# Count stage of a graph network: pairs of 9-node slices built by VectorE alone, records gathered once

### What is the reference?

```python
def _sage_conv(x, src, dst, W_neigh, W_self, b):
    msg = x[src]
    summed = jax.ops.segment_sum(msg, dst, num_segments=N_NODES)
    deg = jax.ops.segment_sum(jnp.ones((src.shape[0],), x.dtype), dst, num_segments=N_NODES)
    mean = summed / jnp.maximum(deg, 1.0)[:, None]
    return x @ W_self + mean @ W_neigh + b
...
    h = xi[dst] + xj[src] + b_pre
    mean = jax.ops.segment_sum(h, dst, N) / degc
    mean_sq = jax.ops.segment_sum(h * h, dst, N) / degc
    mx = jax.ops.segment_max(h, dst, N)
    mn = jax.ops.segment_min(h, dst, N)
...
```

### What does the change do?

A block has 14 slices of 9 destinations instead of eight of 16, each with a window of 3 x 128 records. They are taken in pairs, so a block has seven pieces; a piece has one `hot_s` instruction of 750 elements and six `hot_c` instructions of 226, all on VectorE, and six matmuls of 225 columns. GpSimd builds none. The records of all 350 slices are fetched ahead by three indirect DMAs, one slice's whole window to a partition, and TensorE turns them (nine transposes for each of the three; the first nine stand before the first block, the others in it), from where VectorE takes codes, lows and heavy marks. The per-block window loads by SyncE are gone. ScalarE makes the counts in five pieces, and TensorE's sums wait for one piece at a time. VectorE's loop over the blocks is unrolled.

```diff
-SLICE = 16
-PER_BLOCK = P // SLICE
-WT = 5
-POOL_WT = 1
+SLICE = 9
+PER_BLOCK = 14
+PIECES = PER_BLOCK // 2
+SPAN = PER_BLOCK * SLICE
+WT = 3
...
+COLS = -(-NT * PER_BLOCK // P)
...
@@ SyncE @@
-            with sp.Fori(0, NT) as b:
-                sp.wait_ge(windows_read, b * 3 + 3)
-                for j in range(PER_BLOCK):
...
@@ ScalarE @@
+            def finish_part(b, slot, q):
+
+                if q == 0:
+                    act.wait_ge(picks_made, b + 1)
                 a = A[:, slot].rearrange("p a d -> p (a d)")
-                nc.scalar.activation(a, a, ACT.Abs, bias=half_down, scale=1.0).then_inc(counts_made, 1)
...
+                piece = a[:, q * GT * P:(q + 1) * GT * P]
+                nc.scalar.activation(piece, piece, ACT.Abs, bias=half_down, scale=1.0).then_inc(counts_made, 1)
...
+                if q == NG - 1:
+                    act.wait_ge(counts_made, b * NG + NG)
+                    act.dma_start(counts_v[:, bass.ds(b, 1), :].rearrange("p b q -> p (b q)"), a)\
+                        .then_inc(a_stored[slot], 16)
...
                 act.wait_ge(summed, b + 1)
                 act.wait_ge(a_stored[slot], (b - slot) * 16 + 16)
...
+                for j in range(PIECES):
+                    act.wait_ge(tallied, b * PIECES + (j + 3))
+                    nc.scalar.activation(A[:, slot, :, j * 2 * SLICE:(j + 1) * 2 * SLICE],
+                                         acc[:, (slot + j) % 2, 0:2 * CODES].rearrange("p (d a) -> p a d", a=NT),
                                          ACT.Abs, bias=half_up, scale=1.0).then_inc(counted, 1)
-                    if j == 2 and not first:
-                        finish_block(b - 1, 1 - slot)
+                    if 0 < j <= NG and not first:
+                        finish_part(b - 1, 1 - slot, j - 1)
...
@@ GpSimd @@
-                    for t in range(WT - POOL_WT, WT):
-                        m = nc.gpsimd.tensor_scalar(hot_c[:, (j % 2) * WT + t, :], iota_c, codes[:, j, t:t + 1],
-                                                    heavy[:, j, t:t + 1], ALU.is_equal, ALU.mult)
...
+            for j in range(COLS):
+                nc.gpsimd.indirect_dma_start(
+                    out=aligned[:, j, :], out_offset=None, in_=windows,
+                    in_offset=bass.IndirectOffsetOnAxis(ap=wstartI[:, j:j + 1], axis=0)).then_inc(aligned_in[j], 16)
...
@@ TensorE @@
+            def turn_windows(i, banks):
+
+                pe.wait_ge(aligned_in[i], 16)
+                for c in range(REC):
+                    for t in range(WT):
+                        m = nc.tensor.transpose(ps[:, banks[c], t * P:(t + 1) * P],
+                                                aligned[:, i].rearrange("p (n k) -> p k n", k=WT * REC)[:, t * REC + c],
+                                                ident[:])
+                m.then_inc(aligned_turned, 1)
...
+                for j in range(PIECES):
+                    pe.wait_ge(onehots, b * PIECES + (j + 2))
+                    pe.wait_ge(counted, b * PIECES + (j + 1))
+                    h = (slot + j) % 2
+                    for t in range(PT):
+                        at = t // WT * CODES
+                        m = nc.tensor.matmul(acc[:, h, at:at + CODES], hot_s[:, h, :, t],
+                                             hot_c[:, h * PT + t, 0:CODES],
+                                             start=t % WT == 0, stop=t % WT == WT - 1)
                     m.then_inc(tallied, 1)
...
+                    if not first and j > 1:
+                        pe.wait_ge(counts_made, b * NG + (j - 1 - NG))
+                        add_block(0, b - 1, 3 - slot, 1 - slot, F, (j - 2) * GT, (j - 1) * GT)
...
@@ VectorE @@
+            def take_windows(i, banks):
+
+                dve.wait_ge(aligned_turned, i + 1)
...
+                link(v.tensor_tensor(own[0], got[0], slice_base[:, i * P:i * P + n].unsqueeze(1)
+                                     .to_broadcast([P, WT, n]), ALU.subtract))
+                link(v.tensor_copy(own[1], got[1]))
+                link(v.tensor_copy(own[2], got[2]))
...
-                for j in range(PER_BLOCK):
-
-                    dve.wait_ge(tallied, b * PER_BLOCK + (j + 1))
-                    v.tensor_tensor(hot_s[:, j % 2, 0:NB], iota_s[:, 0:NB],
-                                    lows[:, j, :].unsqueeze(1).to_broadcast([P, NB, WT]), ALU.is_equal)
-                    for t in range(WT - POOL_WT):
-                        m = v.tensor_scalar(hot_c[:, (j % 2) * WT + t, :], iota_c, codes[:, j, t:t + 1],
-                                            heavy[:, j, t:t + 1], ALU.is_equal, ALU.mult)
+                s = b * PER_BLOCK
+                for j in range(PIECES):
+
+                    dve.wait_ge(tallied, b * PIECES + (j + 1))
+                    h = (slot + j) % 2
+                    v.tensor_tensor(hot_s[:, h, 0:NB], iota_s[:, 0:NB],
+                                    lows[:, s + 2 * j:s + 2 * j + 2].rearrange("p j t -> p (j t)").unsqueeze(1)
+                                    .to_broadcast([P, NB, PT]), ALU.is_equal)
+                    for t in range(PT):
+                        i, q = s + 2 * j + t // WT, t % WT
+                        m = v.tensor_scalar(hot_c[:, h * PT + t, :], iota_c, codes[:, i, q:q + 1],
+                                            heavy[:, i, q:q + 1], ALU.is_equal, ALU.mult)
                     m.then_inc(onehots, 1)
                     if j == 1 and not first:
                         pick_first(b - 1, 1 - slot)
 
+            take_windows(0, TURN_BANKS[0])
             make_block(0, 0, first=True)
-            with dve.Fori(0, NT // 2) as i:
-                make_block(i * 2 + 1, 1)
-                make_block(i * 2 + 2, 0)
+            for i in range(1, COLS):
+                take_windows(i, TURN_BANKS[i])
+            for b in range(1, NT):
+                make_block(b, b % 2)
             pick_first(NT - 1, 0)
```

More of the change, by code:

```diff
@@ L31 @@
 assert NB * NT == N and STEPS % (2 * WIN) == 0 and P * STEPS >= E and E % SAMPLE == 0 and NG * GT == NT
-SLICE = 16
-PER_BLOCK = P // SLICE
-WT = 5
-POOL_WT = 1
+SLICE = 9
[3 more added lines that the diff above has]
+WT = 3
 CODES = NT * SLICE
+CODES_PAD = CODES + CODES % 2
 WINDOW = WT * P
+COLS = -(-NT * PER_BLOCK // P)
+TURN_BANKS = [[4, 5, 6], [4, 5, 6], [7, 2, 3]]
 REC = 3
+assert NB <= SPAN <= P and PER_BLOCK % 2 == 0 and PIECES % 2 == 1 and PIECES == NG + 2 and 2 * CODES <= 512
 REC_PAD = WINDOW
@@ L152, in gnn_kernel @@
         records = nc.dram_tensor("records", [(P * STEPS + REC_PAD) * REC], F32).ap()
-        starts = nc.dram_tensor("starts", [2 * P], I32).ap()
         counts = nc.dram_tensor("counts", [NT, P, NT * P], BF16).ap()
@@ L206, in gnn_kernel @@
         tiny = sb("tiny", [P, 48])
+        slices = sb("slices", [P, 9 * COLS])
         stats = sb("stats", [P, 2, GT, 2])
@@ L220, in gnn_kernel @@
         keep = A[:].rearrange("p s a d -> p (s a d)").bitcast(F32)[:, 0:STEPS]
[L222 to L236, removed]
+        PT = 2 * WT
+        hot_s = histf[:, 0:PT * P].bitcast(BF16).rearrange("p (h c t) -> p h c t", h=2, t=PT)
+        o = PT * P
+        hot_c = histf[:, o:o + PT * CODES_PAD].bitcast(BF16).rearrange("p (t c) -> p t c", c=CODES_PAD)
+        o = CHUNKS_TO = max(o + PT * CODES_PAD, 11 * SAMPLE)
+        iota_c = histf[:, o:o + CODES_PAD // 2].bitcast(F16)
+        o += CODES_PAD // 2
         assert o <= 2 * WIN * 2 * F
@@ L241, in gnn_kernel @@
         o = 2 * P
[L242 to L252, removed]
+        jcodeI = rowsf.bitcast(I32)[:, o:o + CODES_PAD]
+        o += CODES_PAD
+        sliceI = rowsf.bitcast(I32)[:, o:o + 2 * COLS]
+        o += 2 * COLS
+        slice_base = rowsf[:, o:o + NT * PER_BLOCK]
+        o += NT * PER_BLOCK
+        iota_s = rowsf[:, o:o + P * PT // 2].bitcast(F16).rearrange("p (c t) -> p c t", t=PT)
+        o += P * PT // 2
         assert o <= 2 * WIN * F
@@ L266, in gnn_kernel @@
         kpos = cf[:, 3 * STEPS + 2:4 * STEPS + 2]
+        n = NT * PER_BLOCK * WT
+        codes, heavy = (hf[:, i * n:(i + 1) * n].rearrange("p (s t) -> p s t", t=WT) for i in range(2))
+        lows = hf[:, 2 * n:2 * n + n // 2].bitcast(F16).rearrange("p (s t) -> p s t", t=WT)
         sf = S[:].bitcast(F32)
+        aligned = sf[:, 0:COLS * WINDOW * REC].rearrange("p (j q) -> p j q", j=COLS)
+        assert COLS * WINDOW * REC <= RING * 2 * PART * P and n % 2 == 0
         srcI = sf.bitcast(I32)[:, 0:WIDE]
@@ L279, in gnn_kernel @@
         o = 3 * NS + REC * STEPS
[L280 to L283, removed]
+        wchunks = msf.bitcast(I32)[:, o:o + 2 * COLS * SAMPLE].rearrange("p (j k) -> p j k", k=SAMPLE)
+        assert o + 2 * COLS * SAMPLE <= 2 * NT * F
+        wjunk = yf[:, 0:COLS * NS].bitcast(F16).rearrange("p (j k) -> p j k", k=NS)
+        wjunk2 = yf[:, 0:2 * COLS * SAMPLE].rearrange("p (j k) -> p j k", k=SAMPLE)
+        recpad = yf[:, COLS * NS:COLS * NS + REC * WT]
+        assert COLS * NS + REC * WT <= NT * F - 2 * NS
```

(96 more changed lines are left out.)

39 lines of the change are left out of this document (13 added, 26 removed).

### What does the profiler show before the change?

How to read it: one execution, slowest core, us unless ns; L and a number is a source line. 1 busy time by engine, 2 the same in 40 slices (tenths; PEclk the granted TensorE clock), 3 DMA queues, 4 the chain that set the end, 5 groups by cost and what they waited for, 6 DMA issues and landing times.

```text
span 2251.8 us, 34874 instructions
## 1 busy us (share of the span) xinstructions
PE 1582.6 (70%) x11524; PEld 1107.1 (49%) x11524; DVE 1747.2 (78%) x4357; ACT 423.9 (19%) x931; POOL 1372.2 (61%) x1116
## 2 busy tenths in 40 slices
PE   0027777667766985488888998385378898898565
PEld 0014455445556984166565666254156566666343
DVE  3988888888868308878888897568788888898657
ACT  3024433343331011011111111012001111111012
POOL 1948888888851300676776777540567676777640
PEclk9997888888889988599999999698589999999787
DMA  3112222222222531467676675421466666776421
GB/s 80 41 45 88 79 76 90 91 76 76 90 103 91 179 102 61 144 217 241 206 234 231 231 238 197 141 59 59 161 215 224 223 226 233 240 239 206 154 93 29
DMA packets 148686, 327.06 MB, mean 145 GB/s; under 512 B 50953, under 2 KB 102474, under 8 KB 148184
## 3 DMA queue, kind: packets, MB, share of 16 engines
q1 hardware_dynamic: 95544, 159.36, 20.8%
q10 hardware_dynamic: 23152, 104.77, 13.1%
q0 software_dynamic: 29872, 61.49, 9.6%
HBM read 172.41 MB, written 153.12 MB: 145 GB/s over the span
## 4 chain that ended last, share of the span: by engine, by line
PE 39%; DVE 38%; DMA 7%; POOL 5%; issue 5%; ACT 4%; SPq 1%; ACTq 0%; DVEq 0%; POOLq 0%
PE ps L1061 17%; PE ps L1145 5%; DVE scanned L1557 4%; PE ps L1074 4%; DVE accs L1907 4%; DMA scanned<-table,rest_idx 4%; DVE scanned L1942 3%; ACT A L691 3%; POOL scanned L945 3%; PE ps L1128 3%; PE ps L1157 3%; DVE scanned L1938 3%; DVE accs L1889 3%; PE ps L1220 2%; PE ps L1273 2%
## 5 line engine op out<-in xcount | busy, mean ns | idle before, releaser
L994 POOL DMA_INDIRECT scanned<-table,rest_idx x784 | 792.2, 1010 | 527.2 <-issue 228.4
L1061 PE MATMUL ps<-big,A 125*128 125x128 bf16 (+1 forms) x7500 | 734.0, 257 | 41.1 <-ACT A L691 24.9
L1061 PEld LDWEIGHTS ps<-big,A 125*128 125x128 bf16 x7500 | 625.0, 104 | 176.2 <-ACT A L691 42.3
L945 POOL TENSOR_SCALAR scanned<-scanned 128x400 bf16<-128x400 f16 x200 | 428.8, 2152 | 104.9 <-PE ps L1074 52.7
L1145 PE MATMUL ps<-S,big 126*128 126x500 bf16 (+1 forms) x1050 | 255.7, 384 | 119.0 <-DVE accs L1907 75.7
L1074 PE MATMUL ps<-scanned 128*128 128x400 bf16 x1000 | 243.7, 383 | 122.6 <-DVE scanned L1557 87.5
L1557 DVE TENSOR_SCALAR scanned<-scanned 128x400 bf16<-128x400 f16 x800 | 315.0, 453 | 0.0
L1938 DVE SCALAR_TENSOR_TENSOR scanned<-scanned,rest_neg 128x128 f32<-128x128 f32 x784 | 271.2, 346 | 49.4 <-DMA scanned<-table,rest_idx 46.7
L1942 DVE SCALAR_TENSOR_TENSOR scanned<-scanned,rest_neg 128x128 f32<-128x128 f32 x784 | 270.3, 345 | 0.0
L1907 DVE TENSOR_TENSOR accs<-accs,ps 128x1000 f32<-128x1000 f32 (+1 forms) x154 | 166.6, 1082 | 99.8 <-PE ps L1157 98.7
L1145 PEld LDWEIGHTS ps<-S,big 126*128 126x128 bf16 x1050 | 99.7, 104 | 230.1 <-DVE accs L1907 100.5
(11 more groups left out here) (309 smaller groups left out, 1561.7 us busy)
## 6 DMA issues: line engine op xcount, KB each, us to landing
rest_history<-scanned SPq DMA_DIRECT2D x112, 896.0 KB
A<-counts ACTq DMA_DIRECT2D x75, 800.0 KB
S<-picks SPq DMA_DIRECT2D x60, 640.0 KB
picks<-S ACTq DMA_DIRECT2D x25, 800.0 KB, 3.4
counts<-A ACTq DMA_DIRECT2D x25, 800.0 KB, 3.3
scanned<-table,rest_idx POOLq DMA_INDIRECT x784
scanned<-records SPq DMA_DIRECT2D x200, 7.5 KB, 1.6
table<-Y SPq DMA_DIRECT2D x10, 320.0 KB, 2.5
```

What stands on the lines that cost most here:

```text
L945: m = nc.gpsimd.tensor_scalar(hot_c[:, (j % 2) * WT + t, :], iota_c, codes[:, j, t:t + 1], heavy[:, j, t:t + 1], ALU.is_equal, ALU.mult)
L994: nc.gpsimd.indirect_dma_start(out=rows[:, w, s, :], out_offset=None, in_=tables[1 + l], in_offset=bass.IndirectOffsetOnAxis(ap=rest_idx[: ...
L1061: m = nc.tensor.matmul(acc[:, bank, 0:width], A[0:NB, slot, a, :], XS[0:NB, a, c, 0:width], start=a == 0 and c == 0, stop=a == NT - 1 and ...
```

### What were the times without the change?

| | |
|---|---|
| time, median of 3 | 2266.04 us |
| profiled execution | 2253.71 us |
| its span | 2251.8 us |
| busy PE, DVE, ACT, POOL over the span | 1582.6, 1747.2, 423.9, 1372.2 us |
| stretch 152 to 661 us (count stage): busy PE, DVE, ACT, POOL | 364.6, 437.5, 196.0, 428.8 us |
| granted TensorE clock in that stretch | 0.84 |
| last VectorE work before the first one-hot, start | 152.70 us |

### What happened to the run time?

Faster: a run takes 5.2% less time than it did.

The kernel after took 2139.44 us (median of 10 runs, 2130.26 to 2156.34), the kernel before 2260.44 us in the same comparison (median of 10 as well; one of them took 5467.5 us and hardly moves the median, the others 2245.04 to 2266.04). The ratio is 0.9475 with a 95% interval of 0.9444 to 0.9505: about 119 us less. The profiled execution took 2140.86 us with a span of 2139.0 us, against the span of 2251.8 us of before.

The account below looks back on a forecast made before the run. The prediction took GpSimd's chain to bound the 20.48 us block before and VectorE the new one at 15.6 us. Its sum was 2266 - 121 + 11 = 2156 us; it predicted 2154 us, range 2112 to 2196.

Parts of the forecast that it names:

- GpSimd's chain sets the block: Count stage before: GpSimd's eight one-hots, 17.2 us, lengthened by ScalarE's 2.95 us counts operation, set the 20.48 us period.
- VectorE becomes the limit: Count stage after: with GpSimd out, VectorE's one-hots, 750-element operations and pick set a block of 15.6 us.
- TensorE and ScalarE were below it: New block: TensorE's tallies roughly 6 us and sums about 5 us, ScalarE about 9 us, against VectorE's 15.6 us.
- the store of a block's counts: End of a block: leaves a few us before its buffer is wanted, but two tally buffers should hide that.
- The cost of a one-hot: VectorE: 0.14 us fixed and 0.51 ns an element, so 0.256 us for each of 42 one-hots, 10.8 us a block.
- The other two VectorE terms: New block on VectorE: seven operations of 750 elements at 0.52 us, 3.7 us, and the pick, about 1.2 us.
- The lengthening beside GpSimd: Prediction's faster case: narrower one-hots that profit from a free GpSimd would give 13.5 us a block and 2105 us.
- The preparations: Added cost: transposes 3 us exposed, copies out of PSUM about 5 us, wider slice search and gathers about 4 us: 11 us.

### Why was the prediction right, and where its reasons were not?

The prediction was 2154 us, with a range of 2112 to 2196 us (its own sum gives 2156 us). The kernel took 2139.44 us for 2260.44 us, ratio 0.9475 (0.9444 to 0.9505).

**The main cause.** VectorE, which builds the one-hots, got less to do and no longer stands still. The narrow slices, in pairs and with their records fetched once, are the largest part of it. The length of the count stage, the part that the change touches, shows this: 516.3 us before; 517.6 us with all one-hots on VectorE alone; 473.0 us with ScalarE's counts in five pieces alone; 464.1 us with both; 386.5 us with the slices narrowed to nine, paired and fetched ahead as well. In this order the counts in pieces bring 43 of the 129.8 us, GpSimd's removal 9 on top of them and nothing alone, and the narrow pairs 78. In another order the shares differ: the kernel after with the counts in one piece has a stage of 400.1 us, so from 517.6 us the narrow pairs bring 117.5 us and the counts in pieces 13.6 us. The narrow pairs are the largest part either way. GpSimd's removal is no cause of the gain once they are there: with one one-hot in six given back to GpSimd the stage took 357.2 us, 29.3 us less.

In the 78 us VectorE's busy time falls by 55 us (427.5 to 372.8: 33 in the `hot_c` one-hots, 15 in `hot_s`, and most of the rest in the conversion of the records, which was done block by block) and its idle time by 23 us, of which waits for TensorE's tally are 17.6 us (20.4 to 2.8). Narrowing, pairing and fetching ahead were not taken apart.

**"GpSimd's chain sets the block" was wrong.** The prediction read 17.2 us of GpSimd's work in a block of 20.48 us as the limit. With GpSimd's work moved to VectorE and nothing else changed, the kernel took 2259.3 us for 2256.7 us, and a block was again 20.48 us. What held the block before was a loop through four engines: VectorE's one-hots and pick (the comparison of a whole block with the limit), ScalarE's 2.95 us counts operation, TensorE's sums and tallies (its matmuls of the counts with the features, and those of the one-hots) behind it, partly at its lower clock (fifteen sum matmuls in 1.78 us for 1.00 us, five of a tally in 1.87 us for 1.01 us), and one of GpSimd's eight one-hots, 2.13 us. GpSimd and VectorE together filled 9.9 us of that loop; with GpSimd's work moved, VectorE filled 9.5 us of it and one tally took 1.87 us for 1.05 us, so the loop stayed as long, now with VectorE idle for 3.04 us in every block. The prediction did name this stretch, as something that "lengthened" GpSimd's chain, but gave the counts in pieces no term of their own; alone they are worth 43 us in wide slices, 53.5 us with all one-hots on VectorE, and still 14 us in the narrow ones. The forecast did not suffer, because it set the measured 20.48 us against what VectorE's own work would take, and never used what held the block before.

**"VectorE becomes the limit" was right.** With one more 226-element one-hot on VectorE in each of the seven pieces the distance between two picks went from 14.64 us, where VectorE hardly waits, to 16.39 us, by seven times 0.249 us within 0.01 us, and the stage grew by 38.7 us. In the kernel after VectorE is idle for 13.7 us of the stage's 386.5 us. TensorE and ScalarE were below it, as forecast, and the store of a block's counts, which now leaves late, kept ScalarE waiting for 40.6 us in the whole stage, while VectorE waited 2.8 us for TensorE.

**The cost of a one-hot came out right by luck.** The prediction split VectorE's times into 0.14 us fixed and 0.51 ns an element, from 625 elements at 0.46 us and 400 at 0.345 us. These are two kinds of operation, and the 0.345 us hold a delay beside GpSimd. Without GpSimd 400 elements take 0.294 us and 226 take 0.249 us, which is 0.19 us fixed and 0.26 ns an element (from two widths only). The old formula gives 0.256 us at 226 elements only because the two lines cross near there, at about 200 elements. The Trainium skill, page "VectorE: DVE Perf Modes", section "The perf-mode tier table", gives `tensor_scalar` on 16-bit data in SBUF four elements a cycle and `tensor_tensor` two; at the 0.96 GHz of the same page an estimate for the first is 0.26 ns an element. The measured slope agrees. By that page the two operations should not have been put on one line. The other two VectorE terms were too high: `hot_s` of 750 elements took 0.46 us for 0.52 us, and the pick 0.96 us for 1.2 us. Together the block was forecast at 15.6 us and came out at 14.85 us, which is 19 us over 25 blocks and more than the whole miss of 15 us.

**The lengthening beside GpSimd is real.** With GpSimd at work the longest 400-element one-hot took 0.655 us, without it 0.385 us; the mean was 0.453 and 0.376 us, but the median 0.374 and 0.376 us, so they were not all slowed: 36% took over 0.5 us, the others no more than without GpSimd. The pick took 1.28 us and 1.05 us. The 625-element comparison did not lengthen (0.543 and 0.550 us). The Trainium skill, page "SBUF — State Buffer", section "Who interferes with whom", has VectorE and GpSimd share a port pair, which a VectorE instruction in a two-port mode, as `tensor_scalar` can be, or a GpSimd one holds for the whole of the instruction while the other is blocked. The runs agree in that one-hots and pick, both `tensor_scalar`, lengthen, and cannot show the lock itself. The lengthening does not make GpSimd useless: one one-hot in six given back to it made the kernel after faster, 2109.41 us.

**The preparations** were put at 11 us, and that was near. VectorE's first instruction for the one-hots starts at 158.08 us for 153.81 us, 4.3 us later, and the records of the second and third fetch cost VectorE 4.1 us within the stage (171.77 to 175.82 us), 8.4 us in all.

**Behind the stage** the profiled execution was 12.7 us longer than the one of before (1594.4 for 1581.7 us), in code that is the same. The profiled executions of the six experiments lie between 1584.6 and 1589.2 us there, so much of the difference is likely scatter between executions; VectorE's wait for gathered rows, 46.7 us before and 61.7 us after, is where it shows. The three that start from the kernel after took 1584.6 to 1589.2 us, the three from the kernel before 1584.8 to 1585.9 us, so a few us may belong to the change; that was not settled.

### What carries over to other kernels?

An engine that is busy for 84% of a period need not be its limit: before moving its work, follow one period's chain round, and see how much of that engine's work really stands in it (here one of GpSimd's eight one-hots) and what the engine that takes the work over will add to the same chain. A long operation that a second engine waits for between two of its own pieces lengthens such a loop; cutting it in pieces, with a wait for each, was worth 43 or 53.5 us in wide slices and 14 us in narrow ones, so its worth depends on the slack around it. Fit fixed and per-element costs from one kind of operation only, and from a stretch in which the same neighbours work. And where several parts change together, undo each from the end as well as adding it from the start: moving GpSimd's work away brought nothing alone, and giving a sixth of it back at the end brought another 29 us.

### What was not expected of the hardware?

- VectorE's `hot_s` comparison took 0.46 us from start to start both with 625 elements (five to the inner group) and with 750 (six): 125 more elements cost nothing. Both have 125 groups, so it looks as if a group of five costs what a group of six does; that was not tried.
- GpSimd's one-hot took 2.15 us for 400 elements and still 1.83 us for 226, so much of it is a fixed cost (an estimate from these two: 1.4 us): narrower work hardly helps it. An expectation of 1.2 us for the 226, in proportion to the elements, was wrong.
- The granted TensorE clock of the stage was 0.83 before, 0.76 with GpSimd's work moved to VectorE, and 0.85 once the counts came in pieces as well. In one block with GpSimd's work moved, 0.50 to 0.53 was granted for 9.9 us, the 1.2 GHz level. It began behind waits of up to 1.85 us for VectorE's one-hots and lasted through TensorE's wait for the counts; before it ended, TensorE worked without a wait. With the counts in pieces too, one block had 0.50 for 3.3 us.
